# A small language-model tower: the router folded into the output product, and its tiles split into an early and a late group

**Trace summary.** One profiled execution on the slowest core, in us unless ns is written; L12 is line 12 of the kernel. 1 busy time (PEld: TensorE's weight loads), 2 busy tenths in 40 slices (PEclk: granted clock), 3 DMA queues, 4 the chain that ended last, 5 costly groups with the idle time before them and its releaser, 6 DMA issues.

```text
span 514.0 us, 23293 instructions
## 1 busy us (share of the span) xinstructions
PE 434.3 (84%) x10671; PEld 353.8 (69%) x10671; DVE 288.7 (56%) x665; ACT 207.7 (40%) x429; POOL 169.0 (33%) x153
## 2 busy tenths in 40 slices
PE   0577998999997898999999999999653569999992
PEld 0356677687776577778778767788542559999991
DVE  3577695785774389488488585452333414444341
ACT  0393643843852475376375354202222012222220
POOL 4755234324322142343252152110000054555321
PEclk9997999999988799999999998855865569999997
DMA  7300000000028000000000000000001466887720
GB/s 251 102 21 3 4 4 4 4 5 26 4 103 354 3 4 24 25 5 24 24 6 24 24 6 24 24 4 23 23 23 39 165 204 194 273 243 219 244 83 31
DMA packets 14702, 36.87 MB, mean 72 GB/s; under 512 B 2154, under 2 KB 7150, under 8 KB 14478
## 3 DMA queue, kind: packets, MB, share of 16 engines
q1 hardware_dynamic: 10862, 24.24, 14.1%
q0 software_dynamic: 3744, 11.15, 7.2%
HBM read 28.18 MB, written 7.21 MB: 69 GB/s over the span
## 4 chain that ended last, share of the span: by engine, by line
PE 75%; DVE 12%; ACT 4%; issue 3%; DMA 3%; POOL 1%; DVEq 0%; ACTq 0%; POOLq 0%
PE ps L1207 8%; PE ps L1217 8%; PE ps L824 6%; PE ps L817 6%; PE ps L929 3%; PE ps L829 3%; PE ps L1159 2%; DVE arena L532 2%; PE ps L836 2%; PE ps L1067 2%; PE ps L905 2%; PE ps L997 1%; PE ps L1186 1%; PE ps L870 1%; PE ps L882 1%
## 5 line engine op out<-in xcount | busy, mean ns | idle before, releaser
L532 DVE SCALAR_TENSOR_TENSOR arena<-arena 128x256 f32<-128x256 f32 x96 | 51.8, 590 | 4.8 <-PE ps L870 3.9
L311 POOL DMA_INDIRECT arena<-kept,arena x23 | 22.1, 962 | 95.5 <-DVE arena L777 66.2
L1207 PEld LDWEIGHTS ps<-arena 128*128 128x128 f32 x368 | 46.1, 197 | 3.9 <-issue 2.8
L1207 PE MATMUL ps<-arena 128*128 128x128 f32 x368 | 46.6, 281 | 2.0 <-ACT arena L487 2.0
L1217 PE MATMUL ps<-arena 128*128 x184 | 43.6, 379 | 0.0
L817 PE MATMUL ps<-arena 128*128 128x256 f32 x128 | 36.1, 431 | 2.6 <-DVE arena L532 2.6
L487 ACT COPY arena<-ps 128x256 f32<-128x256 f32 x23 | 8.5, 371 | 72.7 <-PE ps L1196 72.7
L824 PE MATMUL ps<-arena 128*128 128x256 f32 x128 | 35.9, 428 | 0.0
L1217 PEld LDWEIGHTS ps<-arena 128*128 128x128 f32 x184 | 33.1, 190 | 4.0 <-issue 0.2
L817 PEld LDWEIGHTS ps<-arena 128*128 128x128 f32 x128 | 26.2, 215 | 8.0 <-issue 3.2
L279 POOL TENSOR_TENSOR arena<-arena 128x512 f32<-128x512 f32 x8 | 8.6, 1076 | 66.2 <-ACT arena L370 66.2
(11 more groups left out here) (265 smaller groups left out, 1052.9 us busy)
## 6 DMA issues: line engine op xcount, KB each, us to landing
arena<-W SPq DMA_DIRECT2D x23, 514.0 KB, 4.7
kept<-arena SPq DMA_DIRECT2D x16, 256.0 KB, 2.8
arena<-W SPq DMA_DIRECT2D x8, 512.0 KB, 7.4
arena<-W SPq DMA_DIRECT2D x4, 256.0 KB, 5.4
arena<-b SPq DMA_DIRECT2D x1, 1024.0 KB, 12.9
arena<-consts SPq DMA_DIRECT2D x1, 822.0 KB, 4.7
arena<-kept,arena POOLq DMA_INDIRECT x23, 3.7
out<-arena POOLq DMA_INDIRECT x23, 4.6
```

Of the source, the lines that this page charges most:

```text
L311: pool.indirect_dma_start(out=x_s[q % XB].rearrange("p w x -> p (w x)"), out_offset=None, in_=kept[:, :], in_offset=bass.IndirectOffsetOnA ...
L532: last = V.scalar_tensor_tensor(out=mix[j % 3][:, p, :], in0=xx[:, p].rearrange("p b t -> p (b t)"), scalar=mixed_by[MIXES[j]][:, p:p + 1] ...
L1207: last = mm(ps[:, 2 + b, m * 128:(m + 1) * 128], W1_s[q % WB][:, p * HID + m * 128:p * HID + (m + 1) * 128], x_sT[b][:, p, :], start=p == ...
```

**Old kernel.**

| | us |
|---|---|
| three runs: median (lowest to highest) | 515.3 (512.29 to 522.4) |
| the profiled execution | 515.8 |
| its span, first to last instruction | 514.0 |
| mean granted TensorE clock (1 = 2.4 GHz) | 0.898 |
| busy: PE, DVE, ACT, POOL | 434.3, 288.7, 207.7, 169.0 |

**Task.**

```python
x   = table[tokens] + tok_bias                       # 2048 x 256
h   = layernorm(x); hx = shifted(h) - h              # six mixes h + hx*x_r ... h + hx*x_g
r, k, v = xr @ Wr, xk @ Wk, xv @ Wv; w, a, g = small low-rank gates
S   = S*w + (S a) b' + v k' ; y = S r                # per head of 64, over 512 steps
z   = (headnorm(y)*ln_w + ln_b + (r.k.r_k) v) * g
x2  = x + z @ Wo                                     # residual
hn  = layernorm(x2)
logits = (hn @ w_red) @ normalised(wg).T             # 8 experts
score, e = max and argmax of softmax(logits)
out = x2 + score * (gelu(hn @ W1[e] + b1[e]) @ W2[e] + b2[e])
```

**Patch.**

1. **Router folded.** hn is linear in x2 up to a row's mean and spread, and softmax's maximum does not move with either, so logits come from two sums: from the embedding (`el`, two products of 256 columns in `P.lv` beside v1's, from `xT`, times that row's spread `sd1`) and from z through `wol` = Wo @ w_red' (`Z.l`, four products of eight columns from `zT`). w_red is centred, so the mean drops out. New per slab: in `P.lv` two products and a ScalarE copy, in `F.xn` one VectorE operation, `R.e` (two small transposes, one VectorE multiply) ahead of Q.A0, `Z.l` (TensorE, then seven VectorE operations: sum, top, index, cast, one-hot) ahead of Q.T3. `P.tokk` waits for `R.e`'s multiply, `O.zT` for the slab before's `O.add`, `O.out` for `Z.l`. `wl` and `wol` are made by `E.*` in turns -2 and -1. `R.T`, `R.L`, `N.xn` are gone.
2. **Norm behind the gather.** `kept` holds x2 once and four scalars (rstd, -mean*rstd, score, 0), 1040 bytes a row; `keep_scalars` writes them per group; `T.n` (VectorE) normalises each gathered tile.
3. **Two groups.** Group 1 is the 12 tiles of slabs 0 to 5. Of its 1536 rows at least ceil((1536 - 8*127)/128) = 5 expert tiles are full whatever the tokens are (`FIRST`). `G.*` routes it within slab 7's recurrence: counts, ranks, owners, lists. `H.*` routes the last four tiles and makes the other 18 expert tiles' lists. Each list is now made from one-hot rows of 128 places times 128 slots (`list_of`: 24 VectorE operations for group 1, 8 for group 2).
4. **A new last order.** `LAST` writes out, for all engines, everything from slab 7's Q.X0 on, the 23 tiles (T.x, T.h, T.o on TensorE; T.f and T.s, the gathers and scatters, on GpSimd) included. Five W1 loads follow group 1's owners; six W1 buffers for four. ScalarE's tables are loaded as steps need them (`use`).
5. **Loads.** W2 and b2 are loaded behind the fourth gather of the embedding, at the start; w_red and wg ahead of Wk; Wo also transposed (256 KB).

```diff
+G1 = 6
+T1 = G1 * CH
+T2 = TILES - T1
...
+FIRST = -(-(T1 * 128 - E * 127) // 128)
+LATE = SORTED - FIRST
+AHEAD = 3
...
-Q.X2:0 P.vga:1 R.T2:0 F.xx:2 Q.T2:0 R.L2:0 P.key:1 P.wup:1 Q.W0:0 O.zT:-1 P.lg:1 N.rs:-2 Q.X3:0 R.T3:0 P.cum:1 P.vc:1 N.lm:-2 P.decay:1 N.xn:-2
-R.T6:-1 Q.T3:0 P.rt:1 R.L3:0 Q.A0:0 P.kP:1 P.ar:1 P.tokk:1 P.bP:1 Q.S0:0 R.T4:0 P.k:2 P.M:1 F.stats:3 F.rstd:3 P.q:1 O.out:-1 R.L6:-1 R.L4:0
...
+Q.X2:0 P.vga:1 F.xx:2 Q.T2:0 E.fold:2 P.key:1 P.wup:1 Q.W0:0 O.zT:-1 P.lg:1 N.rs:-2 Q.X3:0 P.cum:1 P.vc:1 N.lm:-2 P.decay:1
+Z.l:-1 Q.T3:0 P.rt:1 R.e:1 Q.A0:0 P.kP:1 P.ar:1 P.tokk:1 P.bP:1 Q.S0:0 P.k:2 P.M:1 F.stats:3 F.rstd:3 E.out:1 P.q:1 O.out:-1
...
+LAST = """Q.X0:7 O.red:6 Q.T0:7 O.yn:6 Q.X1:7 N.st:5 Q.T1:7 N.rs:5 N.lm:5 G.dif:0 G.exp:0 G.cnt:0 Q.X2:7 O.zT:6 G.rank:0 Q.T2:7 Z.l:6 Q.W0:7 Q.X3:7
+G.score:0 Q.T3:7 Q.A0:7 G.own:0 Q.S0:7 Q.W1:7 Q.A1:7 G.list:0 G.turn:0 Q.S1:7 O.sq:7 G.rows:0 T.f:0 O.out:6 O.red:7 O.yn:7 O.add:6 O.zT:7
+T.n:0 T.x:0 N.st:6 N.rs:6 Z.l:7 T.n:1 T.h:0 O.out:7 T.x:1 O.add:7 N.lm:6 N.st:7 N.rs:7 T.o:0 T.s:0 T.n:2 N.lm:7 H.dif:0 T.h:1 T.x:2 H.exp:0
+H.cnt:0 H.rank:0 H.score:0 T.n:3 T.o:1 T.h:2 H.list:0 T.x:3 T.s:1 H.own:0 T.o:2 H.turn:0 T.h:3 H.rows:0 T.f:1 T.n:4 T.s:2 T.x:4 T.o:3 T.s:3
+T.h:4 T.n:5 T.x:5 T.n:6 T.h:5 T.n:7 T.x:6 T.n:8 T.o:4 T.h:6 T.x:7 T.n:9 T.s:4 T.o:5 T.h:7 T.s:5 T.x:8 T.o:6 T.s:6 T.n:10 T.h:8 T.x:9 T.o:7
...
+            sp.wait_ge(s["rows_in1"], 16 * CH)
             for e in range(E):
                 sp.dma_start(W2_sb[:, e * HC * C:(e + 1) * HC * C], W2[e]).then_inc(s["w2_in"], 16)
...
+            def keep_scalars(part, first, last):
+                of = kept[1 + first * 128:1 + last * 128, :].rearrange("(t p) x -> p t x", p=128)
+                sp.wait_ge(s["scal_ok"], part)
+                sp.dma_start(of[:, :, C:C + 4], scal[:, first:last, :]).then_inc(s["first_kept" if part == 1 else "late_kept"], 16)
...
+                keep(i)
+            sp.wait_ge(s["tokb_ok"], SLABS)
+            sp.wait_ge(s["g_ok"], SLABS)
+            sp.wait_ge(s["qg_ok"], 2)
+            sp.wait_ge(s["u_ok"], 4 * (SLABS - 1) + 1)
+            keep_scalars(1, 0, T1)
             sp.wait_ge(s["owner_u"], 1)
-            for q in range(SORTED):
...
+                elif step == "T.f":
...
+                        pool.wait_ge(s["u_ok"], 4 * (SLABS - 1) + 1)
+                        pool.wait_ge(s["qg_ok"], 2)
+                        pool.wait_ge(s["first_kept"], 16 * (G1 + 1))
+                        pool.wait_ge(s["lists_ok"], 1)
+                        for q in range(FIRST):
+                            fetch(q)
+                    else:
+                        pool.wait_ge(s["late_kept"], 16 * (SLABS - G1 + 1))
+                        pool.wait_ge(s["lists_ok"], 2)
+                        for q in range(FIRST, AHEAD + XB):
...
+                elif step == "T.s":
+                    pool.wait_ge(s["o2_ok"], n)
...
+                    pool.indirect_dma_start(out=out[:, :], out_offset=bass.IndirectOffsetOnAxis(ap=(rows_u if i < FIRST else out_u)[:, i:i + 1], axis=0),
+                                            in_=o_s[i % 2], in_offset=None).then_inc(s[f"o_out{i % 2}"], 16)
+                    if AHEAD <= i < SORTED - XB:
+                        fetch(i + XB)
+
...
                     act.wait_ge(s["lv_ps"], n)
-                    A.copy(low_v[0:32, :], ps[0:32, 0, 0:NT]).then_inc(s["lv_ok"], 1)
+                    A.copy(low_v[0:32, :], ps[0:32, 0, 0:NT])
+                    after(act, "el_ps", i)
+                    A.copy(el_T[64:64 + E, :], ps[64:64 + E, 0, 0:NT]).then_inc(s["lv_ok"], 1)
...
-                elif step == "N.xn":
-                    act.wait_ge(s["lessm2_ok"], n)
-                    act.wait_ge(s["res_kept"], 16 * n)
-                    for t in range(i * CH, (i + 1) * CH):
-                        last = A.activation(xn2[:, t, :], res[:, t, :], ACT.Identity, scale=rstd2[:, t:t + 1], bias=less_mean2[:, t:t + 1])
-                    last.then_inc(s["xn2_ok"], 1)
...
+                elif step == "T.x":
+                    b = i % 2
+                    act.wait_ge(s["xsT_ps"], n)
+                    after(act, "h_ps", i - 1)
+                    A.copy(x_sT[b], ps[:, 0, b * C:(b + 1) * C].rearrange("p (a t) -> p a t", a=2)).then_inc(s["xsT_ok"], 1)
...
+                elif step == "R.e":
+                    tiles = slice(i * CH, (i + 1) * CH)
+                    dve.wait_ge(s["el_ps"], n)
+                    V.tensor_tensor(emb_lg[:, tiles, :], ps[:, 0, 0:CH * E].rearrange("p (t e) -> p t e", e=E),
+                                    sd1[:, tiles].unsqueeze(2).broadcast_to([128, CH, E]), ALU.mult).then_inc(s["el_kept"], 1)
+                elif step == "Z.l":
+                    tiles = slice(i * CH, (i + 1) * CH)
+                    dve.wait_ge(s["el_kept"], n)
+                    dve.wait_ge(s["zl_ps"], n)
+                    V.tensor_tensor(logits[:, tiles, :], ps[:, 7, 0:CH * E].rearrange("p (t e) -> p t e", e=E), emb_lg[:, tiles, :], ALU.add).then_inc(s["logits_ok"], 1)
+                    dve.wait_ge(s["logits_ok"], n)
...
+                elif step in ("G.score", "H.score"):
+                    part = step == "H.score"
+                    mine = slice(T1, TILES) if part else slice(0, T1)
+                    dve.wait_ge(s["exp_ok"], 1 + 2 * part)
+                    V.reduce_sum(esum[:, mine], ex[:, mine, :], axis=AX.X).then_inc(s["exp_ok"], 1)
+                    dve.wait_ge(s["exp_ok"], 2 + 2 * part)
+                    dve.wait_ge(s["lessm2_ok"], SLABS if part else G1)
+                    V.reciprocal(score[:, mine], esum[:, mine]).then_inc(s["scal_ok"], 1)
...
+                elif step == "T.n":
+                    b = i % 2
+                    dve.wait_ge(s[f"xs_in{i % XB}"], 16 * (i // XB + 1))
+                    after(dve, "xsT_ps", i - 1)
+                    V.tensor_scalar(x_n[b], x_s[i % XB][:, 0:C], x_s[i % XB][:, C:C + 1], x_s[i % XB][:, C + 1:C + 2], ALU.mult, ALU.add).then_inc(s["x_n_ok"], 1)
...
+            def list_of(first, last, before):
+                dve.wait_ge(s["route"], routed(before))
+                for t in range(first, last):
+                    V.tensor_scalar(wanted[:, t, :], cst["slots"], slot_f[:, 1, t:t + 1], cst["row_no"][:, t:t + 1], ALU.is_equal, ALU.mult)
+                    V.tensor_scalar(at_slot[:, t, :], cst["slots"], slot_f[:, 0, t:t + 1], None, ALU.is_equal).then_inc(s["slot_ok"], 1)
...
-                        pe.wait_ge(s["fold_ok"], 2)
+                    pe.wait_ge(s["fold_ok"], 2)
                     for kt in range(2):
-                        last = mul(ps[0:32, 0, 0:NT], v1_sb[:, kt, :], mix[2][:, kt, :], start=kt == 0, stop=kt == 1)
+                        mul(ps[0:32, 0, 0:NT], v1_sb[:, kt, :], mix[2][:, kt, :], start=kt == 0, stop=kt == 1)
+                        last = mul(ps[64:64 + E, 0, 0:NT], wl[:, kt, :], xT[:, kt, 1:CH + 1, :].rearrange("p c t -> p (c t)"), start=kt == 0, stop=kt == 1)
...
+                elif step == "R.e":
+                    pe.wait_ge(s["lv_ok"], n)
+                    pe.wait_ge(s["invp_ok"], n)
+                    after(pe, "el_kept", i)
+                    for c in range(CH):
+                        last = nc.tensor.transpose(ps[:, 0, c * E:(c + 1) * E], el_T[64:64 + E, c * 128:(c + 1) * 128], ident[64:64 + E, 64:64 + E])
+                    last.then_inc(s["el_ps"], 1)
+                elif step == "Z.l":
+                    pe.wait_ge(s["fold_ok"], 3)
+                    pe.wait_ge(s["zT_ok"], n)
+                    after(pe, "logits_ok", i)
+                    for c in range(CH):
+                        for kt in range(2):
+                            last = mul(ps[:, 7, c * E:(c + 1) * E], zT[:, kt, c * 128:(c + 1) * 128], wol[:, kt, :], start=kt == 0, stop=kt == 1)
+                    last.then_inc(s["zl_ps"], 1)
...
                 elif step == "P.tokk":
                     pe.wait_ge(s["kP_ok"], n)
+                    pe.wait_ge(s["el_kept"], n)
                     to_tokens(kP, 0).then_inc(s["tokk_ps"], 1)
...
                 elif step == "O.zT":
                     pe.wait_ge(s["z_ok"], n)
+                    after(pe, "slab_ok", i)
...
+                elif step == "G.cnt":
+                    pe.wait_ge(s["u_ok"], 4 * (SLABS - 1) + 1)
+                    pe.wait_ge(s["onehot_ok"], G1)
+                    mul(ps[:, 3, 0:T1 * E], cst["before"], flat(onehot[:, 0:T1, :]), start=True, stop=True)
+                    mul(ps[:, 3, T1 * E:2 * T1 * E], ones_sb, onehot[:, 0:T1, :].rearrange("p t e -> p e t"), start=True, stop=True).then_inc(s["cnt_ps"], 1)
...
+                elif step == "G.list":
+                    for t in range(T1):
+                        if t % 2 == 0:
+                            pe.wait_ge(s["slot_ok"], t + 2)
+                        last = mul(ps[:, 2, 0:128], wanted[:, t, :], at_slot[:, t, :], start=t == 0, stop=t == T1 - 1)
```

(44 more changed lines are left out.)

641 lines of the change are left out of this document (346 added, 295 removed).

**Outcome.** New time over old: 0.954, so faster.

The changed kernel takes 495.5 us (median of 10 executions, 485.3 to 500.2) against 513.2 (506.9 to 522.4) for the kernel before: ratio 0.954 with an interval of 0.947 to 0.961, faster. The forecast was 490 with a range of 475 to 506, ratio 0.951. The profiled execution is 494.6 us long with a span of 492.7. Executions of one kernel spread over some 3% here, and their mean granted clock goes with it (0.933 in the changed kernel's execution of 485.3 us, 0.905 in that of 500.2); ratios leave the longer executions out, and where no ratio is left, medians with ranges are given and the reading rests on the trace.

What follows compares the result with a forecast made beforehand. TensorE bounds ordinary turns; behind slab 7's turn 47 us are a chain of small steps. 333.6 + 70.3 + 6.5 = 410.4; with 68.8 + 9.4, 488.6; plus 1.8 outside the span, 490.4, so 490 us, range 475 to 506.

Steps and rivals of the forecast that it cites:

- The first part: Everything up to slab 7's turn, which began at 330.94 before and was forecast to begin at 333.6.
- Head: Stretch before the turns: the W2 load and router fold moved there were to cost 1.5 us (0 to 4).
- Turns: Ordinary turns: new steps add 13.4 us, while turns 2 and 3 give back 12.2 without load and fold.
- the lower bound of 7.9: Least cost of the new steps in the turns, if ScalarE's copy and VectorE's wait are covered; forecast 13.4.
- the prediction's own sign of being wrong: One of its listed signs: the forecast is wrong if ordinary turns grow by over 3 us.
- rival C: New short waits at R.e and Z.l drop the clock in seven turns: 37 us, so 527; chance 0.07.
- Slab 7's turn to the sixth W1 product: Recurrence 26.5, first list to first tile 15.2, second group 28.6, plus 5 for clock and 1.5 for instruction delays.
- The rest: Last 18 tiles at 3.74 us each, 68.8 in all, then an unchanged end of 9.4.
- rival E: Four more ScalarE table loads each show a drain of 1.4 us where VectorE waits for exp: 494; chance 0.03.
- A: Early tiles run at the lower clock, costing all 14 us instead of 5: 499; chance 0.14.
- B: The early group hides nothing, so 15.9 us of tile products come on top: 506; chance 0.10.
- D: Without the old router, slab 7's recurrence keeps the full clock, 12 us less: 478; chance 0.10.

Runs made afterwards that it cites:

- e1: The changed kernel run once more, unaltered; 494.5 us (492.0 to 502.6), ratio 0.969.
- e3: The changed kernel with its five early tiles worked through behind the second group's lists, not between its steps; 509.6 us, ratio 0.995.
- e3b: As e3, but each early tile's W1 product issued ahead of the W2 product of the tile before; 507.5 us (499.5 to 508.0).
- e9: The changed kernel repeated, on one chip with other runs; 500.4 us (494.6 to 504.8), ratio 0.971.
- e6: The changed kernel with the load of W2 and b2 put back into turn 2; 506.5 us (496.1 to 512.1), no ratio.
- e7: The changed kernel with Z.l moved behind P.k and unread wide products added in turn 6; 486.5 us (481.6 to 497.7), ratio 0.957.
- e4: The kernel before with only the W2 and b2 load moved behind the first gathers of the embedding; ratio 0.994 (0.988 to 1.000).
- e8: e7 with ten unread products of 256 columns spread over slab 7's recurrence; 496.1 us (491.9 to 503.8), ratio 0.964.
- e5: The kernel before with eight unread narrow product records added ahead of Q.T3; 521.4 us against 509.6, ratio 1.029.

**Why the prediction was right.**

The sum was 490.4 for a profiled execution of 494.6: four misses, +2.6, +2.4, -3.2 and +2.3. That the total came closer than its parts is luck: three were too low by 7.3 together, one too high by 3.2. The first part was low beyond one trace: slab 7's turn, forecast at 333.6, starts at 338.56 to 341.25 in five (the changed kernel, e1, e3, e3b, e9).

**Head, forecast +1.5, measured +4.1 (58.11 for 54.02).** The cause was wrong too: in e6, without the W2 load there, the head is as long (58.71). One step stands on the chain that was harmless before:

```profile
26.94 2.79 DVE L612 SCALAR_TENSOR_TENSOR arena<-arena 128x2 f32<-128x2 f32 x1 [1.56 <-ACT arena L406]
...
27.55 2.15 POOL L316 TENSOR_TENSOR arena<-arena 128x512 f32<-128x512 f32 x2
```

An operation of two columns takes 2.79 us and ends at 29.73, as GpSimd's two additions end at 29.70. The Trainium skill ("SBUF — State Buffer", *Who interferes with whom*) says that a VectorE instruction with two SBUF inputs contends with a GpSimd instruction that reads SBUF, and both rows are of those kinds. In e7 the same step came, by chance, a little further ahead of the additions:

```profile
26.43 0.16 DVE L612 SCALAR_TENSOR_TENSOR arena<-arena 128x2 f32<-128x2 f32 x1 [1.56 <-ACT arena L406]
...
27.18 2.14 POOL L316 TENSOR_TENSOR arena<-arena 128x512 f32<-128x512 f32 x2
```

It took 0.16, and the head 54.61, with the load at its start. The fourteen traces fall into the same groups. In ten the row takes 2.78 to 2.80, and the heads are 55.78 (e4) to 58.77; in e8 it takes 1.66, with a head of 56.33; in the kernel before, in e5 and in e7 it takes 0.16, with heads of 53.98 to 54.61. Whenever it is long it ends within 0.03 us of the additions. So the wait makes the head long, together with the lower clock that follows (some 14 us of it in this trace, 7 before); load and fold cost 0.6 in e7, within the 0 to 4 of the forecast.

**Turns, forecast +1.2 (13.4 less 12.2), measured +3.6.** Both terms were mis-sized. Turns 2 and 3 give back 87.9 - 83.2 = 4.7 in this trace and not 12.2: part of their length before were falls of the clock, and such falls come without the load. In this trace's full turns at 1.00 the new steps cost less than 2.0: TensorE's busy time goes from 37.1 to 38.1, about Z.l and R.e alone, and turn 4 from 37.84 to 38.72, so ScalarE's copy and VectorE's wait are covered, which was the lower bound of 7.9. That isn't so in every turn: turn 5 of e3 stands at 1.00 too and lasts 40.26, for 37.5 before. What the sum had at nothing is the clock: falls of about 3.3 us each (38.5 to 42) in three of the turns 1 to 5. Turns 2, 3 and 5 thus met the prediction's own sign of being wrong, growth by over 3 us. This is rival C's mechanism, at a quarter of its 37 us; C put it down to waits, and the counts above point to the place of the narrow products.

**Slab 7's turn to the sixth W1 product, forecast 76.8, measured 73.6.** The recurrence took 26.1 for 26.5, but not by the terms of the forecast: the clock was 0.61 and not 0.5 throughout, and TensorE was busy 22.6 and not 24.8, so the close length is luck too. From the first list to the first tile 12.1 for 15.2: G.list's 24 products take 2.9 us and not 5.3, since the clock had risen and the earlier trace rows showed them at the lower one. The second group took 35.4 for 33.6: VectorE is busy 19.2 (17.3 forecast), but the last gather takes 6.7 for 3.8 beside the W1 loads. VectorE isn't full there; the steps wait for one another in turn. Of the 1.5 for instruction delays little showed: up to the first list no wait of TensorE in this trace is an "issue" gap, and right behind it one is of 0.83.

**The rest, forecast 78.2, measured 80.5.** A tile takes 3.78 and not 3.74, and the last W2 product waits 0.84 for VectorE's sum of the tile before (L912). T.n costs nothing, as said: TensorE is busy 70.1 of 71.0 us.

**What was costed at nothing.** The scalars' write landed after 3.2 us, for an estimate of 10.3:

```profile
kept<-arena SPq DMA_DIRECT2D x1, 24.0 KB, 3.2
```

A table load between the early tiles, and the operations ahead of it and behind it:

```profile
383.85 0.37 ACT L543 COPY arena<-ps 128x256 f32<-128x256 f32 x1 [1.83 <-PE ps L1355]
384.24 1.28 ACT L393 ACT_TABLE_LOAD   x1
385.53 0.30 ACT L513 ACTIVATE arena<-arena 128x2 f32<-128x2 f32 x1
```

0.02 us lies ahead of the load and 0.01 behind it, so the drain of rival E doesn't show. Of the other rivals, A's clock came in part (0.87 in the last leg), B is out by e3b, and D's clock did not come by itself; brought about by added products, in e8, it was not paid out.

**What to carry to other kernels.**

In a stage that TensorE bounds, try small products where wide ones run beside them: here a run of narrow ones made longer by one us came with more falls of the clock, each worth three times the products. Count such falls over several traces: one trace without them proved little, and the times hardly showed the difference. When a stage is long in one execution, see in a second whether its length belongs to the work or to a clock fall that may as well come elsewhere, before it is booked as a gain. Work put between the steps of a serial chain can pay even where it delays that chain: here 9 us of delay, and 11 us gained.
